# A state-space stage whose chunk products are put in blocks, with the decay on B and no barriers around the stage

### What does this kernel compute?

```python
zxbca = x @ W_in.T
x_t, z_t, b_t, c_t, a_log = jnp.split(zxbca, [D_INNER, 2 * D_INNER, ...], axis=-1)
decay = jnp.exp(-jnp.exp(a_log))

def step(states, inp):
    xt, bt, ct, dec = inp
    states = states * dec[:, :, None, None] + xt[..., None] * bt[:, :, None, :]
    yt = jnp.einsum('bhpn,bhn->bhp', states, ct) + xt * D
    return (states, yt)
...
y = y * jax.nn.silu(z_t)
y = (y - mu) * jax.lax.rsqrt(var + EPS) * gamma + beta
return y @ W_out.T
```

### Which lines change?

In the SSM stage the four chunks of a unit are no longer worked on one by one: all intra products stand together, then all products with the states, then (behind the scores of the next unit) all updates of the next unit. The two projections in between still separate the blocks. The seven states of a head pair have places of their own, and the product with the zero state of the first chunk is left out. The decay to the end of the chunk is put on B (before B is turned) and no longer on X. GpSimd computes it for the whole batch in eight steps during the layer-1 feed-forward, and a DMA spreads it (wdec). The barriers before and behind the stage are gone; single waits stand in their place, the last Z, y_square and add_skip move into the output projection, and its first inputs are made before the SSM ends. The products of gamma and beta with W_out, made by TensorE in the first phase before and brought round through DRAM, are now summed by VectorE during the first layer-1 feed-forward. The diff, cut to its core:

```diff
-PHASES = 7
+PHASES = 5
...
-        ssm_state = fixed("ssm_state", [P, 2, P])
+        ssm_state = fixed("ssm_state", [P, STATES, P])
...
-        mt1 = shared("mt1", [P, 2, 2, HALF])
+        mt1 = shared("mt1", [P, 2, HALF])
...
+
+        def state_index(u, j):
+
+            return u // 2 * STATES + min(4 * (u % 2) + j, STATES - 1)
...
-                    if b == 0 and k == 1:
-                        sp.dma_start(w_out[:], a["w_out"]).then_inc(w_out_in, 16)
-                    if b == 0 and k == SHARED_TILES:
-                        sp.wait_ge(affine_copy, 1)
-                        sp.dma_start(affine_dram, affine_rows[:]).then_inc(affine_out, 16)
-                        sp.wait_ge(affine_out, 16)
-                        sp.dma_start(affine[:], affine_dram.partition_broadcast(P)).then_inc(affine_in, 16)
...
-                sp.wait_ge(dec_out, 32 * (b + 1))
+                sp.wait_ge(suffix_step, SUFFIX * (b + 1))
+                sp.dma_start(dec_dram[2], dec_w[:]).then_inc(dec_out, 16)
+                sp.wait_ge(dec_out, 48 * (b + 1))
...
-                        sp.wait_ge(s_st.sem, s_st.done(4 * (u - 2) + 3))
+                        sp.wait_ge(s_bw.sem, s_bw.done(u - 1))
+                        for k in range(2):
+                            sp.dma_start(wdec[64 * k:64 * k + 64, :],
+                                         dec_dram[2, 2 * h + k:2 * h + k + 1, toks].broadcast_to([64, HALF])).then_inc(wdec_in, 16)
+                        sp.wait_ge(s_st.sem, s_st.done(STATES * (n - 1) + (3, STATES - 1)[hf]))
...
+                def decay_suffix():
+
+                    w = dec_w[:].rearrange("p (c t) -> p c t", t=P)
+                    pool.wait_ge(s_dec.sem, s_dec.done(b))
+                    nc.gpsimd.memset(w[:, :, P - 1:P], 1.0)
+                    nc.gpsimd.tensor_copy(w[:, :, 0:P - 1], dec_t[:].rearrange("p (c t) -> p c t", t=P)[:, :, 1:P]).then_inc(suffix_step, 1)
+                    for k in range(SUFFIX - 1):
+                        reach = 1 << k
+                        pool.wait_ge(suffix_step, SUFFIX * b + k + 1)
+                        nc.gpsimd.tensor_tensor(w[:, :, 0:P - reach], w[:, :, 0:P - reach], w[:, :, reach:P], ALU.mult).then_inc(suffix_step, 1)
+                decay_suffix()
                 raw = w_raw[:, 0:KT * XZBC].rearrange("p (k c) -> p k c", k=KT)
                 split_lo(split_ssm(b, 0), w_in[0][1][:], raw, w_in[0][0][:])
-                end_phase(pool, b, 4)
...
-                end_phase(pool, b, 5)
-
-                pool.wait_ge(affine_in, 16)
...
             def out_proj1(b):
 
+                last = 2 * HP * (b + 1) - 1
+                if b == 0:
+                    pe.wait_ge(affine_sum, 2 * NT)
+                    pe.wait_ge(s_mt.sem, s_mt.done(2 * last + 1))
+                    for x in range(2):
+                        mm = nc.tensor.matmul(ps[:, 4, x * DM:(x + 1) * DM], ones[:], affine[:, x, :], start=True, stop=True)
+                    mm.then_inc(affine_mm, 1)
+                pe.wait_ge(s_btok.sem, s_btok.done(last))
+                pe.wait_ge(s_cp.sem, s_cp.done(last))
+                pe.wait_ge(s_xtok.sem, s_xtok.done(last))
+                pe.wait_ge(s_z.sem, s_z.done(last))
                 for hf in range(2):
+                    if hf == 1:
+                        pe.wait_ge(s_yg.sem, s_yg.done(last))
+                        pe.wait_ge(p_var.sem, p_var.done(b))
+                        pe.wait_ge(affine_copy, 1)
...
+                        if hf == 0 and t == 4:
+                            pe.wait_ge(s_acc.sem, s_acc.done(last))
+                            pe.wait_ge(s_st.sem, s_st.done(STATES * HP * (b + 1) - 1))
                             for x in range(2):
                                 for c in range(NC):
...
-                    if b == 0 and c == NC // 2:
-                        pe.wait_ge(w_out_in, 16)
-                        for t in range(NT):
-                            mm = nc.tensor.matmul(ps[0:2, 0, 0:DM], gamma_beta[:, t, :], w_out[:, t, :], start=(t == 0), stop=(t == NT - 1))
-                        mm.then_inc(affine_mm, 1)
...
 
                 def b_turn(u):
-                    pe.wait_ge(s_b.sem, s_b.done(u))
-                    turn(0, bT[:]).then_inc(s_trb.sem, 1)
...
                     mm.then_inc(s_sc.sem, 1)
 
-                def ssm_update(u, m, c):
-                    if c % 4 == 0:
-                        pe.wait_ge(s_btok.sem, s_btok.done(u))
-                        pe.wait_ge(s_xw.sem, s_xw.done(u))
-                    if c == NC - 1:
+                def unit_updates(u):
+
+                    pe.wait_ge(s_btok.sem, s_btok.done(u))
+                    pe.wait_ge(s_xtok.sem, s_xtok.done(u))
+                    pe.wait_ge(s_st.sem, s_st.done(state_index(u - 1, 3)))
+                    for j in range(4 - u % 2):
+                        mm = nc.tensor.matmul(ps[:, 7, j * P:(j + 1) * P], b_tok[:, j, :], x_tok[:, j, :], start=True, stop=True)
+                    mm.then_inc(s_up.sem, 1)
+
+                def unit_intra(u):
+
+                    pe.wait_ge(s_xtok.sem, s_xtok.done(u))
+                    pe.wait_ge(s_mt.sem, s_mt.done(2 * u + 1))
+                    pe.wait_ge(s_yg.sem, s_yg.done(u - 1))
+                    for j in range(4):
+                        toks = slice(j * P, (j + 1) * P)
+                        for h in range(2):
+                            q = slice(64 * h, 64 * h + 64)
+                            mm = nc.tensor.matmul(ps[q, 6, toks], x_tok[:, j, q], mt1[:, h, toks], start=(j == 0), stop=(u % 2 == 0 and j == 0),
+                                                  skip_group_check=True)
+                    mm.then_inc(s_i.sem, 1)
+
+                def unit_from_states(u):
+
+                    pe.wait_ge(s_cp.sem, s_cp.done(u))
+                    for j in range(4):
+                        c = 4 * (u % 2) + j
+                        if c == 0:
+                            continue
+                        pe.wait_ge(s_st.sem, s_st.done(state_index(u, j - 1)))
+                        mm = nc.tensor.matmul(ps[:, 6, j * P:(j + 1) * P], ssm_state[:, c - 1, :], cTp[:, j * P:(j + 1) * P], start=False, stop=True,
+                                              skip_group_check=True)
+                    mm.then_inc(s_y.sem, 1)
+
+                def ssm_unit(u):
+
+                    ahead = u < 2 * HP * (b + 1) - 1
+                    if ahead:
+                        project_x(u + 1)
+                        project_b(u + 1)
+                        x_turn(u + 1)
+                    unit_intra(u)
+                    if not ahead:
+                        project_z(u)
+                        unit_from_states(u)
                         return
-                    pe.wait_ge(s_st.sem, s_st.done(m - 1))
-                    nc.tensor.matmul(ps[:, 7, 0:P], b_tok[:, c, :], xw[:, c, :], start=True, stop=True).then_inc(s_up.sem, 1)
-
-                def ssm_outputs(u, m, c):
-                    toks = slice(c % 4 * P, (c % 4 + 1) * P)
-                    if c % 4 == 0:
-                        pe.wait_ge(s_xtok.sem, s_xtok.done(u))
-                        pe.wait_ge(s_mt.sem, s_mt.done(2 * u + 1))
-                        pe.wait_ge(s_yg.sem, s_yg.done(u - 1))
-                    for h in range(2):
-                        q = slice(64 * h, 64 * h + 64)
-                        nc.tensor.matmul(ps[q, 6, toks], x_tok[:, c, q], mt1[:, u % 2, h, toks], start=True, stop=False, skip_group_check=True)
-                    if c % 4 == 0:
-                        pe.wait_ge(s_cp.sem, s_cp.done(u))
-                    pe.wait_ge(s_st.sem, s_st.done(m - 1))
-                    nc.tensor.matmul(ps[:, 6, toks], ssm_state[:, c % 2, :], cTp[:, c * P:(c + 1) * P], start=False, stop=True,
-                                     skip_group_check=True).then_inc(s_y.sem, 1)
-
-                def ssm_unit(u):
-
-                    ahead = u < 2 * HP * (b + 1) - 1
-                    for j in range(4):
-                        c, m = 4 * (u % 2) + j, 4 * u + j
-                        if ahead and j == 0:
-                            project_x(u + 1)
-                        if ahead and j == 1:
-                            project_c(u + 1)
-                            x_turn(u + 1)
-                        if ahead and j == 2:
-                            project_b(u + 1)
-                        if j == 3:
-                            project_z(u)
-                            if ahead:
-                                b_turn(u + 1)
-                        ssm_update(u, m, c)
-                        ssm_outputs(u, m, c)
-                        if ahead and j == 2:
-                            unit_scores(u + 1)
+                    project_c(u + 1)
+                    b_turn(u + 1)
+                    unit_from_states(u)
+                    project_z(u)
+                    unit_scores(u + 1)
+                    unit_updates(u + 1)
 
```

(214 more changed lines are left out.)

58 lines of the change are left out of this document (29 added, 29 removed).

### What does the profiler show before the change?

How to read it: one execution, slowest core, us unless ns; L and a number is a source line. 1 busy time by engine, 2 the same in 40 slices (tenths; PEclk the granted TensorE clock), 3 DMA queues, 4 the chain that set the end, 5 groups by cost and what they waited for, 6 DMA issues and landing times.

```text
span 1877.0 us, 28890 instructions
## 1 busy us (share of the span) xinstructions
PE 1740.0 (93%) x10712; PEld 1419.1 (76%) x10712; DVE 1228.1 (65%) x2039; ACT 752.1 (40%) x1379; POOL 682.6 (36%) x482
## 2 busy tenths in 40 slices
PE   5997999898999999998969969998989999999988
PEld 2886677787777777776948857777877777777778
DVE  4233788654578877887743348885545788878857
ACT  3333454333433333333634334543343333333335
POOL 0353443100035555454414534341001455555534
PEclk9998999999999999999979999999999999999989
DMA  3332010001222222221023320000022222222200
GB/s 110 94 118 112 18 35 1 1 1 63 78 86 94 90 91 91 91 90 34 13 68 99 112 100 17 35 1 1 1 85 70 89 91 93 91 92 91 90 18 24
DMA packets 50014, 120.94 MB, mean 64 GB/s; under 512 B 6082, under 2 KB 10692, under 8 KB 49236
## 3 DMA queue, kind: packets, MB, share of 16 engines
q1 hardware_dynamic: 49876, 119.10, 19.3%
HBM read 116.39 MB, written 2.69 MB: 63 GB/s over the span
## 4 chain that ended last, share of the span: by engine, by line
PE 70%; DVE 10%; POOL 7%; issue 5%; ACT 5%; DMA 2%; SPq 1%; POOLq 0%; DVEq 0%; ACTq 0%
PE ps L531 28%; PE ps L588 6%; PE ps L862 6%; PE ps L612 5%; PE ps L858 5%; PE ps L838 4%; PE ps L800 3%; PE ps L848 3%; POOL silu_g L441 3%; PE ps L567 2%; POOL rb L459 2%; POOL fw_lo L426 2%; PE ps L717 2%; PE ps L718 2%; PE ps L698 2%
## 5 line engine op out<-in xcount | busy, mean ns | idle before, releaser
L417 POOL TENSOR_TENSOR w_in_lo<-w_raw,w_in_hi 128x1024 fp32r<-128x1024 f32 x32 | 76.6, 2394 | 449.1 <-ACT w_in_hi L906 449.1
L531 PE MATMUL ps<-xnT_hi,w_in_hi 128*128 128x512 f32 x512 | 226.9, 443 | 3.9 <-DVEq L320 3.9
L531 PE MATMUL ps<-xnT_hi,w_in_lo 128*128 128x512 f32 x512 | 203.6, 398 | 0.0
L531 PE MATMUL ps<-xnT_lo,w_in_hi 128*128 128x512 f32 x512 | 202.6, 396 | 0.0
L1633 DVE SCALAR_TENSOR_TENSOR ssm_state<-ssm_state,pdec,ps 64x64 f32<-64x64 f32 x448 | 125.2, 279 | 106.1 <-PE ps L848 100.6
L459 POOL TENSOR_TENSOR rb<-ra,rb 128x512 f32<-128x512 f32 x80 | 118.1, 1476 | 200.0 <-DVE rb L1475 199.9
L1596 DVE TENSOR_TENSOR_SCAN lmat<-dec,ident 128x512 f32<-128x512 f32 x128 | 170.6, 1333 | 3.9
L1291 DVE TENSOR_TENSOR hid<-ps,silu_g 128x512 f32<-128x512 f32 (+1 forms) x80 | 55.2, 690 | 171.2 <-POOL silu_g L441 106.5
L493 POOL TENSOR_TENSOR yt<-yg,sz 128x512 f32<-128x512 f32 x64 | 81.7, 1277 | 226.2 <-DVE yg L1642 226.2
L531 PE MATMUL ps<-xnT_hi,fw_hi 128*128 128x512 f32 x312 | 126.9, 407 | 8.6 <-DVE fw_lo L1309 3.9
L1605 DVE TENSOR_TENSOR xw<-x_tok,lmat 128x512 f32<-128x512 f32 x64 | 128.8, 2013 | 6.0 <-issue 0.4
(11 more groups left out here) (188 smaller groups left out, 4600.7 us busy)
## 6 DMA issues: line engine op xcount, KB each, us to landing
dec<-dec_dram SPq DMA_DIRECT2D x64, 512.0 KB, 3.7
w_raw<-in_w_in SPq DMA_DIRECT2D x32, 512.0 KB, 4.4
pdec<-dec_dram SPq DMA_DIRECT2D x128, 128.0 KB, 2.9
fw_raw<-in_fw SPq DMA_DIRECT2D x40, 384.0 KB, 3.1
w_out<-in_w_out SPq DMA_DIRECT2D x3, 2048.0 KB, 8.8
w_raw<-in_w_qkv SPq DMA_DIRECT2D x8, 768.0 KB, 4.3
comb<-comb_dram SPq DMA_DIRECT2D x8, 512.0 KB, 3.6
w_out<-in_w_o SPq DMA_DIRECT2D x2, 2048.0 KB, 10.2
```

The source lines that it names most:

```text
L531: mm = nc.tensor.matmul(out, left(l, k), right(r, k), start=(j == 0), stop=(j == len(steps) - 1))
```

### What were the times without the change?

| what | value |
|---|---|
| time, median of 3 runs | 1886.28 us (1884.67 to 1887.5) |
| profiled execution | 1878.73 us, span 1877.0 us |
| TensorE (PE) busy | 1740.0 us, 93% |
| VectorE (DVE) busy | 1228.1 us, 65% |
| ScalarE (ACT) busy | 752.1 us, 40% |
| GpSimd (POOL) busy | 682.6 us, 36% |
| share of the chain that ended last | PE 70%, DVE 10%, POOL 7%, issue 5%, ACT 5% |
| mean granted TensorE clock | 0.969 of full |

### What happened to the run time?

Run time went down by 3.5%.

| | before | after |
|---|---|---|
| median time | 1885.47 us (1882.74 to 1887.5, 4 runs) | 1819.89 us (1815.6 to 1821.87, 4 runs) |
| span of the profiled execution | 1877.0 us | 1819.6 us |
| TensorE busy | 1740.0 us | 1671.8 us |
| VectorE busy | 1228.1 us | 1148.8 us |

The ratio is 0.965, with a 95% interval from 0.9627 to 0.9673: the kernel is faster by 65.6 us in the medians and by 57.4 us between the two profiled executions.

What follows compares the result with a forecast made beforehand. TensorE was taken as the bound in the steady SSM stage. Gains of 54 us (units), 24 us (entry and exit, both batches) and 4 us (first phase) sum to 82 us, giving 1804 us, between 1778 and 1836.

Steps and rivals of the forecast that it cites:

- The gain per unit: Steady SSM stage, TensorE: small products in blocks save 0.85 us of an 11.54 us unit, 54 us over 64 units.
- The intra products: Steady SSM unit, TensorE: in a block they fall from 1.48 to an estimated 1.1 us per unit.
- Updates and state products: Steady SSM unit, TensorE: blocks, with half a state product per unit dropped, save together another 0.55 us.
- The price of 0.22 us: Steady SSM unit, TensorE: estimated time of each update or state product within a block.
- VectorE, forecast to carry no more load and to fit: Steady SSM stage: X's weighting is swapped for an equal-sized operation on B; about 9.3 us per unit fits under 10.7.
- The entry of the stage: Start of the SSM stage: without barriers, projections and prepared inputs fill TensorE's idle time, 5 us per batch with the clock.
- The exit: End of the SSM stage: without barriers, TensorE's 7.28 us idle of 40 is largely filled, 7 us per batch with the clock.
- The first phase: Start of the kernel: the affine products (gamma and beta) leave it, perhaps 4 us gained.
- The way to a slower kernel: Each SSM unit: TensorE waits for VectorE's state run or B's detour, 1.7 us, giving 1912 us; chance of slower 0.05.

### Why was the prediction right, and where its sum was off?

The prediction of 1804 us, between 1778 and 1836, held the measured 1819.89 us. Two errors of opposite sign lie under it, and that they partly cancelled was luck: the gain in the units was larger than forecast, and the gain around the stage was eaten by three costs that the sum did not have. Between the two profiled executions the 60 steady units gain 66.4 us, the first unit of each batch loses 14.6 us for both together, and the way from the decay to the first scores loses 11.4; 7.7 us are gained up to the first decay and 9.4 from the last scores on. But for rounding that is the 57.4 us between the two.

**The main cause.** The kernel is faster because TensorE, which was and stays busy without a gap in the steady state-space stage, makes its small float32 products in blocks of one operand form. The same instructions at the same place took 1822.82 us with the state products in a block, and 1871.36 us with 128x64 intra products and 128x128 state products alternating by chunk: 48.5 us from this one order. The kernel before, measured along with these two, took 1880.54 us, 57.7 us more than the one in blocks. A change of form costs about 0.17 us: alternating puts six more changes into one kind of unit and four into the other, and these units took 1.04 and 0.70 us longer. By the trace's records a unit had ten changes of form before, on average, and has four after. Six changes at 0.17 us are 1.04 us, and the half state product that is left out is another 0.11 (an estimate from 0.22 us for a product in a row of its kind): 1.15 us, close to the 1.10 us by which a unit became shorter. The Trainium skill, in "TensorEngine Tiling (Array Packing)" under Key Properties, says that a change of tiling mode drains the engine. The trace agrees in so far as each change costs time, with 2.98 us alternating against 1.94 in blocks and no wait shown in either.

**The gain per unit, forecast as 0.85 us, was 1.10 us** (11.65 to 10.55 us on average). The mechanism was right and the size too small. The intra products fell by 0.45 us where 0.38 was reckoned. Updates and state products fell by 0.32 and 0.43 us where 0.55 together was reckoned; about 0.1 us went back to other joints, such as Z to the scores. The price of 0.22 us that the forecast set for a full-height product in a block was about right (0.23 us for an update, 0.20 for a state product). What came out too small is the saving reckoned from it: 0.55 us follows only if a state product took 0.24 us before. That holds where a projection followed, which the forecast's rows do not show, but it took 0.41 where the scores followed. The forecast had no price for a change of form by itself. Over the 60 steady units 1.10 us make 66 us.

**VectorE, forecast to carry no more load and to fit,** went from 80.46 to 72.73 us busy in 100. That relief is not the gain: with the old weighting of X put back beside the new one (88.11 us busy) the kernel took 1818.78 us and the unit 10.55 us.

**The entry of the stage, forecast to gain 5 us per batch without its barrier, is the step that failed.** From the decay to the first scores the kernel lost 9.7 us in the first batch and 1.7 in the second, and the first unit behind lost 8.1 and 6.5 us more. The sum treated the barrier's removal as free of what came in with it:

- The new load of wdec stands in SyncE's queue ahead of the second head pair's input weights and waits for VectorE. TensorE then stood still for 4.66 and 3.88 us. With these weights issued first the kernel took 1805.41 us, and the first unit fell from 17.8 and 16.2 us to 10.5: 12.9 us in all.
- GpSimd's seven multiplications for the decay to the chunk's end stretch VectorE's operations at the start of the layer-1 feed-forward. Without them the kernel took 1804.82 us, about 13 us less, with an uncertainty of some 5 us.
- The sums of gamma and beta with W_out moved onto VectorE in the first batch's feed-forward, whose chain TensorE waits for. Without fifteen of their sixteen terms the kernel took 1809.19 us, and that stage lost exactly the 8.4 us by which the first batch was longer than the second.

With these costs away the gain is there, but it is smaller than the forecast. The second batch has no sums, and without the decay steps 60.1 us passed there from decay to first scores, in place of 61.2 before: 1.1 us of gain. TensorE was idle for 3.8 us of that stretch in place of 6.8, but the mean clock was 0.91 in place of 0.94, and the last 22 us ran at 0.84, just as before. That the kernel after runs these last 22 us at 1.00 in the second batch is thus not shown to come from the barrier's removal. In the first batch the costs taken off singly (71.3 - 8.4 - 6.4) would leave 56.5 us, the forecast 5 us less than before; no run leaves out both, and the 60.1 us of the second batch speak against it.

**The exit, forecast at 7 us per batch,** gave 8.2 us at the end of the kernel (78.8 to 70.6 us from the last score block), and 6.7 in the first batch up to the first store (56.2 to 49.5). TensorE's longest wait there fell from 6.8 us to 1.5, but its idle time in a window of 40 us only from 7.28 to 6.05 us. The clock in the window rose from 0.83 to 0.96, which at the same work is worth about 5 us of 40 (an estimate from the two clocks): the larger part came with the clock.

**The first phase, forecast at 4 us, gave 10.2** by the first attention projection (172.8 to 162.6 us): the products of gamma and beta had taken 9.1 us of TensorE and 2.5 us of waiting for their weights there. Of these 10.2 us the sums on VectorE take 8.4 back later.

**The way to a slower kernel, that TensorE would wait in each unit for the run of states or for B's detour,** did not come about: TensorE was busy for 100.00 us of 100 in the steady stage.

What stays open: between the first batch's stores and the second batch's dec_t some 5.5 us were lost (the exit gained 6.7, the whole stretch 1.2). A new wait for the cleared attention state accounts for 1.5 us. About 4.2 us lie behind the second batch's first attention projection, where 279.0 us pass up to dec_t at a mean clock of 0.96, in place of 274.8 at 0.99. In the first batch the same stretch took 279.3 us at 0.96 in the kernel after, and 274.9 at 0.99 in the kernel that alternates by chunk, whose code there is the same. So this part may be the clock's spread between executions; no run isolates it.

### What carries over to other kernels?

Where TensorE is the bound and makes many small products, count the changes of operand form in a unit, not only the products: here two changes cost 0.35 us, more than one product of either form in its block (0.23 and 0.13 us). When a reorder adds a load, look at what stands behind it in the same queue, since a DMA that waits holds back the next unit's weights. Work that moves to an engine "with time to spare" has to be priced in the stage it moves to: the feed-forward had no slack on VectorE's chain, although VectorE was busy for only 65% of the whole span.

### What did the runs show of the hardware that was not expected?

VectorE's operations with two inputs in SBUF took 2.06 and 2.35 us in place of 0.75 and 0.68 while GpSimd worked on only 32 partitions (seven operations, 14.60 us together); in the same stretch an operation that reads PSUM kept its 0.68 us. The Trainium skill, in "SBUF — State Buffer" under Who interferes with whom, names a port pair that both engines share as an exclusive lock. The trace agrees: without GpSimd's seven operations the two took 0.75 and 0.68 us. The old weighting of X, also with both inputs in SBUF, took 2013 ns on average before, and 0.68 us at 510.05 us, when GpSimd was idle; this fits, but was not tried by itself.
